# Two chained attention blocks on eight cores: the second attention's additions queued behind its filler matmuls, its row-sum matmuls two steps later, own buffers for the last head's contexts, first weights and last store in quarters

**Trace summary.** One profiled execution on the slowest core, in us unless ns is written; L12 is line 12 of the kernel. 1 busy time (PEld: TensorE's weight loads), 2 busy tenths in 40 slices (PEclk: granted clock), 3 DMA queues, 4 the chain that ended last, 5 costly groups with the idle time before them and its releaser, 6 DMA issues.

```text
span 2015.9 us, 30299 instructions; the slowest of 8 cores (2009.9 to 2015.9 us)
## 1 busy us (share of the span) xinstructions
PE 1916.7 (95%) x10286; PEld 993.2 (49%) x10286; DVE 1130.0 (56%) x1974; ACT 966.4 (48%) x1331; POOL 244.0 (12%) x360
## 2 busy tenths in 40 slices
PE   6999999999899999999999999999999999899997
PEld 2444455544444444646546464464645546344443
DVE  0389899988834642254545555555554545543433
ACT  0388888888733433144443535344354443532221
POOL 2011111111141540000000000000000000100000
PEclk9999999999999999999999999999999999999999
DMA  9522212221796974212222223222132210394752
GB/s 153 109 43 53 51 45 64 43 53 43 118 192 177 287 212 112 42 22 42 53 42 39 42 38 61 46 35 46 29 61 43 53 38 12 69 202 112 219 188 84
DMA packets 89255, 170.01 MB, mean 84 GB/s; under 512 B 39320, under 2 KB 55824, under 8 KB 79888
## 3 DMA queue, kind: packets, MB, share of 16 engines
q0 software_dynamic: 27168, 59.77, 19.2%
q1 hardware_dynamic: 61792, 107.77, 18.6%
q10 hardware_dynamic: 144, 0.52, 0.1%
HBM read 185.62 MB, written 33.80 MB: 109 GB/s over the span
## 4 chain that ended last, share of the span: by engine, by line
PE 89%; DVE 3%; DMA 3%; issue 2%; ACT 2%; POOL 1%; DVEq 0%; SPq 0%; ACTq 0%; POOLq 0%
PE pj L309 30%; PE s_ps L428 11%; PE c_ps L650 11%; PE pj L1126 11%; PE s_ps L928 10%; PE pj L928 5%; PE c_ps L928 3%; PE l_ps L928 2%; PE s_ps L798 1%; PE l_ps L562 1%; DMA ws<-wq 1%; ACT pt L440 1%; DMA z<-x_res 1%; PE pj L393 1%; PE pj L629 0%
## 5 line engine op out<-in xcount | busy, mean ns | idle before, releaser
L440 ACT ACTIVATE pt<-s_ps,mbias 128x1024 bf16<-128x1024 f32 (+2 forms) x640 | 631.1, 989 | 500.5 <-PE s_ps L428 380.5
L309 PE MATMUL pj<-bufA,ws 128*128 128x512 bf16 x2048 | 489.3, 384 | 12.1 <-DVE mbias L410 9.5
L650 PE MATMUL c_ps<-pt,v 128*128 128x512 bf16 (+3 forms) x1280 | 341.4, 349 | 8.8 <-ACT cf L663 7.4
L309 PEld LDWEIGHTS pj<-bufA,ws 128*128 128x128 bf16 x2048 | 199.6, 99 | 249.4 <-issue 27.9
L497 DVE TENSOR_TENSOR acc<-acc,pt 128x1024 f32<-128x1024 f32 x180 | 219.9, 1222 | 94.6 <-ACT pt L440 91.1
L1126 PE MATMUL pj<-wv,bufA 128*128 128x256 bf16 x2048 | 241.6, 274 | 10.6 <-DVE mbias L410 10.0
L309 PE MATMUL pj<-bufB,ws 128*128 128x512 bf16 x896 | 244.2, 380 | 0.1
L448 POOL TENSOR_SCALAR_AFFINE_SELECT pt<-pt 128x256 bf16<-128x256 bf16 x256 | 120.8, 473 | 931.2 <-ACT pt L440 916.8
L1126 PEld LDWEIGHTS pj<-wv,bufA 128*128 128x128 bf16 x2048 | 199.5, 98 | 50.7 <-issue 13.1
L650 PEld LDWEIGHTS c_ps<-pt,v 128*128 128x128 bf16 x1280 | 124.5, 98 | 145.7 <-issue 23.8
L956 ACT ACTIVATE sqs<-z 128x512 f32<-128x512 f32 x128 | 80.5, 629 | 237.0 <-DVE z L951 227.9
(11 more groups left out here) (136 smaller groups left out, 1813.4 us busy)
## 6 DMA issues: line engine op xcount, KB each, us to landing
rb<-rr_res SPq DMA_DIRECT2D x116, 256.0 KB, 4.0
ws<-wqk POOLq DMA_DIRECT2D x32, 512.0 KB, 6.1
z<-x SPq DMA_DIRECT2D x16, 1024.0 KB, 6.6
x_res<-z SPq DMA_DIRECT2D x16, 1024.0 KB, 7.2
z<-x_res SPq DMA_DIRECT2D x16, 1024.0 KB, 6.7
out<-z SPq DMA_DIRECT2D x15, 1024.0 KB, 8.7
bufB<-xT POOLq DMA_DIRECT2D x16, 512.0 KB, 37.1
ws<-wq POOLq DMA_DIRECT2D x16, 512.0 KB, 5.6
```

The costliest lines, as they stand in the source:

```text
L309: tok = P.pe(lambda t, c=c, b=b: t.matmul(pj[b][:, :], lhs(c), rhs(c), start=(c == 0), stop=(c == NCH - 1)), waits=wt, inc=(c == NCH - 1))
L440: self.exp_tok[g] = P.ac(lambda s: s.activation(pt[:, 0:n], sp[:, 0:n], AF.Exp, bias=mbias[h % 2][:, :]), waits=[self.s_tok[g], self.mb_ok ...
L650: last = t.matmul(c_ps[:, q0:q0 + n], self.vbuf(h)[:, c * 128:(c + 1) * 128], pt[:, o:o + n], start=(beg and n_ == 0), stop=(end and n_ == 1))
```

**Timings so far.**

| | before |
|---|---|
| time, median of 3 runs | 2015.5 us (2014.95 to 2017.12) |
| the profiled execution | 2017.47 us |
| its span on the slowest core, core 4 | 2015.9 us |
| spans of the eight cores | 2009.9 to 2015.9 us |
| TensorE busy | 1916.7 us (95%) |
| VectorE busy | 1130.0 us (56%) |
| ScalarE busy | 966.4 us (48%) |
| TensorE's share of the chain that ended last | 89% |

**Computes.**

```python
def block1(x):                       # 16 query heads, one key/value head
    qkv = x @ Wqkv.T + b
    q, k, v = split(qkv)             # 2048, 128, 128 columns
    p = softmax(causal(q_h @ k.T / sqrt(128)))      # for each head h
    return concat_h(p @ v) @ out_w.T + out_b

def block2(x):                       # keys and values for each head
    q, k, v = split(x @ (Wa * col_scale))           # 120 + 8 columns a head
    # w_rec > 0.1 swaps the last 8 columns of q and k of a head
    p = softmax(causal(q_h @ k_h.T / sqrt(128)))
    return concat_h(p @ v_h) @ Wp

x = layernorm(x + block1(x))
x = layernorm(x + block2(x))
```

**Modification.** Only the second attention has a tile for the transposition (`turned`). There, `add_up` (the sums of the next step, and the transposition at the end of a window) is now called after the filler of the step and no longer before it. The cast to l4hi and the subtraction to l4lo are emitted right after the last window's transposition. The matmul that uses them comes at step 21, that is step 1 of the next head, where it was step 19; the reciprocal moves from step 1 to 2, and the loads and multiplications that follow it are one step later each. In the last head the contexts of windows 1 and 2 are copied to rb2[0] and tr2, and no longer wait for one of the five buffers. At the start wk1, wv1 and the first window of x are loaded in interleaved quarters. The last tile's normalisation and store are cut in four parts on two queues, where there were two.

```diff
-    tok_wk = P.dma("gpsimd", "lwk", wk1[:, :], wq_d[16, :, :])
-    tok_wv = P.dma("gpsimd", "lwv", wv1[:, :], wq_d[17, :, :])
-    load_x(0, 4)
+    tok_wk, tok_wv = [], []
+    for i in range(4):
+        sl = slice(i * 512, (i + 1) * 512)
+        tok_wk.append(P.dma("gpsimd", f"lwk{i}", wk1[:, sl], wq_d[16, :, sl]))
+        tok_wv.append(P.dma("gpsimd", f"lwv{i}", wv1[:, sl], wq_d[17, :, sl]))
+        load_x(0, 4, [i])
...
         def turn(self, w):
...
+            if w == NW - 1:
+                t = P.ve(lambda v: v.tensor_copy(l4hi[:, :], l4[:, :]),
+                         waits=[self.turn_ok, self.hl_free[0]])
+                self.l4_ok = P.ve(lambda v: v.tensor_sub(l4lo[:, :], l4[:, :], l4hi[:, :]),
+                                  waits=[t])
 
         def lsum_turned(self, h):
 
-            t1 = P.ve(lambda v: v.tensor_copy(l4hi[:, :], l4[:, :]),
-                      waits=[self.turn_ok, self.hl_free[0]])
-            t2 = P.ve(lambda v: v.tensor_sub(l4lo[:, :], l4[:, :], l4hi[:, :]), waits=[t1])
-            self.l4_ok = t2
...
-            self.l_tok[h] = P.pe(mm, waits=[t2, tok_quads, self.r_tok.get(h - 1), bank_free[7]])
+            self.l_tok[h] = P.pe(mm, waits=[self.l4_ok, tok_quads, self.r_tok.get(h - 1), bank_free[7]])
...
+        def cbuf(self, h, w):
+
+            if h == H - 1 and self.cf_last[w] is not None:
+                return self.cf_last[w], None
+            m = (h * NW + w) % len(self.cf)
+            return self.cf[m], m
...
             if end:
-                m = (h * NW + w) % len(self.cf)
-                cf = self.cf[m]
+                cf, m = self.cbuf(h, w)
+                free = [self.cf_free[m]] if m is not None else \
+                    [self.turn_ok, self.norm_tok[(H - 3, NW - 1)]]
                 self.c_free = P.ac(lambda s: s.copy(cf[:, :], c_ps[:, :]),
-                                   waits=[t, self.cf_free[m]])
+                                   waits=[t] + free)
...
+        def add_up(self, g, n, todo):
+            for what, hh, w in todo:
+                if what == "split" and not self.turned:
+                    self.split_hi(w)
+            if g + 1 < n:
+                self.sums(g + 1)
+            for what, hh, w in todo:
+                if what == "split":
+                    (self.turn if self.turned else self.split_lo)(w)
+
         def run(self, target):
...
                 todo = plan.get(g, [])
-                early = self.fold_out or self.turned
-                if not early and g + 1 < n:
-                    self.sums(g + 1)
-                for what, hh, w in todo:
-                    if what == "split" and not self.turned:
-                        self.split_hi(w)
-                if early and g + 1 < n:
-                    self.sums(g + 1)
-                for what, hh, w in todo:
-                    if what == "split":
-                        (self.turn if self.turned else self.split_lo)(w)
+                if not self.turned:
+                    self.add_up(g, n, todo)
...
                 self.feed(target(h, i))
+                if self.turned:
+                    self.add_up(g, n, todo)
                 if g > 0:
                     self.values(g - 1)
...
-                for half in (0, 1):
-                    zh = z[:, half * (D // 2):(half + 1) * (D // 2)]
+                for part in range(4):
+                    zh = z[:, part * (D // 4):(part + 1) * (D // 4)]
...
-                    finish_part(j, z, t, half)
+                    finish_part(j, z, t, part)
...
     at2 = Att("a2", H, lambda h: k2[h % 2], lambda h: q2[h % 2], lambda h: v2[h % 3], bufB, pt2,
-              acc2, f2, False, [], [], cf2, rb2, rl2, r42, (0, 4, 10, 18), (0, 0, 0, 19), 1,
-              (2, 4, 6, 8), (4, 6, 8, 10), tr2)
+              acc2, f2, False, [], [], cf2, rb2, rl2, r42, (0, 4, 10, 18), (0, 0, 0, 21), 2,
+              (3, 5, 7, 9), (5, 7, 9, 11), tr2, [None, rb2[0], tr2, None])
...
-    def finish2_part(j, z, tok, half):
-        o = half * (D // 2)
-        stored.append(P.dma("sync" if half == 0 else "scalar", f"sl{half}",
-                            out_d[j * 128:(j + 1) * 128, o:o + D // 2], z[:, o:o + D // 2],
+    def finish2_part(j, z, tok, part):
+        o = part * (D // 4)
+        stored.append(P.dma("sync" if part % 2 == 0 else "scalar", f"sl{part}",
+                            out_d[j * 128:(j + 1) * 128, o:o + D // 4], z[:, o:o + D // 4],
                             waits=[tok]))
```

More of the change, by code:

```diff
@@ L260, in build_program, with load_x @@
     tok_x = {}
-    def load_x(w, parts):
+    def load_x(w, parts, which=None):
         n = NCH // parts
-        for i in range(parts):
+        for i in which or range(parts):
             t = P.dma("gpsimd", f"xt{w}_{i}", xT3[:, w, i * n:(i + 1) * n, :],
@@ L326, in __init__ @@
         def __init__(self, tag, row0, kbuf, qbuf, vbuf, ctx, pt, acc, fold, fold_out, hi, lo,
-                     cf, rb, rb_own, r4, split_at, l_at, r_at, bc_at, norm_at, turned=None):
+                     cf, rb, rb_own, r4, split_at, l_at, r_at, bc_at, norm_at, turned=None,
+                     cf_last=None):
             self.tag, self.row0 = tag, row0
@@ L338, in __init__ @@
             self.turn_ok, self.l4_ok = None, None
+            self.cf_last = cf_last or [None] * NW
             self.kbuf, self.qbuf, self.vbuf, self.ctx = kbuf, qbuf, vbuf, ctx
@@ L611, in norm @@
                 self.rb_free[n] = t
-            self.cf_free[m] = t
+            if m is not None:
+                self.cf_free[m] = t
             self.norm_tok[(h, w)] = t
@@ L791, in build_program @@
     set_free = [[None] * 4, [None] * 4]
-    start_w = [(wk1, tok_wk), (wv1, tok_wv), (ws[0], ws_tok[0]), (ws[1], ws_tok[1])]
+    start_w = [(wk1, tok_wk), (wv1, tok_wv), (ws[0], [ws_tok[0]] * 4), (ws[1], [ws_tok[1]] * 4)]
     vt_ok = {}
@@ L799, in start_mm @@
                                        start=(c == 0), stop=(c == NCH - 1)),
-                    waits=[tw, tok_x[(w, c)]] + ([set_free[w % 2][kind]] if c == 0 else []),
+                    waits=[tw[c // 4], tok_x[(w, c)]] + ([set_free[w % 2][kind]] if c == 0 else []),
                     inc=(c == NCH - 1))
```

**Outcome.** Faster: a run takes 2.6% less time than it did.

The kernel with the change takes 1963.4 us (median); the kernel before took 2015.9 us beside it. The ratio is 0.9739, 95% interval 0.9722 to 0.9756: faster by 52.5 us. Some executions of every kernel have a die that runs at a lower clock throughout and are some per cent longer; all times and ratios here leave these out. The profiled execution took 1963.73 us, its slowest core spans 1962.2 us, and TensorE is busy for 1894.5 us of it, 97%.

What follows compares the result with a forecast made beforehand. TensorE was taken as the bound in the second attention, losing time only in short stalls. Terms 26 + 11 + 4 + 5 + 0.5 gave about 46 us, counted as 43: 2015.5 - 43, about 1972 us, range 1958 to 1992.

Steps and rivals of the forecast that it cites:

- The row sums' matmul: Second attention, 15 heads: emitting cast and subtraction earlier and the matmul two steps later removes 26 of 27.1 us of stalls.
- The wait for mbias: Second attention's filler matmuls: with the additions behind the filler, waits for the new shift lose 11 of 19.5 us.
- a stall of 1.3 us should shrink to about 0.55 us: Filler matmuls waiting for mbias: each stall shrinks this far, with 0.28 us estimated for reduction and hand-overs.
- The clock: Second attention: some 10 us of full speed are missing; with fewer pauses half, 5 us, may come back.
- Own room for the last head's contexts: Last head: the wait for copies out of c_ps, at most 7.4 us, ends; 4 us counted, VectorE still behind transfers.
- The first weights in quarters: Kernel start: gives nothing, as TensorE runs on from the arrival of ws behind the same bytes in either order.
- The last store in quarters: End of the kernel: the store in quarters gives perhaps 0.5 us.
- The other side: Second attention: filler's copies and blends hold additions, exponentials 0.2 us late in 300 steps, about 2029 us; slower by over 0.2%: 0.04.

**Why the prediction was right, and which of its terms were too small.**

Forecast were 1972 us and a gain of 43 us, from the waits of the profile before; measured were 1963.4 us and 52.5 us. The mechanism is the one that was forecast, waits behind the additions and the clock behind the waits. That the sum came so near is in part luck: three gains were too small (7 us for mbias, 5 for the clock, and 4.6 us that the list of waits hides), and part of it was taken back by terms that were too large or at nothing (own room, the first weights, the waits of the last head).

**The main cause.** In the second attention's first 15 heads TensorE no longer stands still for small results of VectorE that were queued behind the additions, and as a result it is no longer put down to 1.2 GHz afterwards. These heads take 851.0 us where they took 906.3 us, 55.2 us less, on the mean of eight cores. On the slowest core, where it is 56.3 us, the parts add up: 41.3 us are waits of these heads in the list of before (23.0 for the row sums' l4lo, 18.3 for mbias), 10.2 us are the granted clock, which from 850 us on is now 1.00 throughout, and about 4.6 us are hidden in the list itself (an estimate: a matmul of 512 columns is shown as 379 ns, but in a row they start 0.216 us apart, so each of the 28 pauses costs 0.16 us more than the idle time shown). That is 56.1 us. The sum holds to about 1 us only: 0.7 of the 10.2 us fell into the pauses themselves, and 1.7 us of clock that this core lost ahead of 850 us before the change are left out.

**The row sums' matmul** was to lose 26 of its 27.1 us of waits. It lost all 27.1. But only 23.0 of them lay in the 15 heads. The other 4.1 us lay at the start of the last head, where TensorE now waits 2.4 us for exponentials, which themselves wait for mbias (1.8 us of it); with the sums' part alone (cast and subtraction earlier, matmul two steps later) the wait there was 5.1 us, and the last head took 40.5 us where it had taken 39.9.

**The wait for mbias** was to lose 11 of 19.5 us, since the reduction and its hand-overs would still stand in the way: the step "a stall of 1.3 us should shrink to about 0.55 us". This term was too small: 18.3 us went. Before, VectorE had the additions, their fold, the transposition (L533) and its reduction (L535) to do first (start us, us, engine, line, operation, count, and in brackets the wait; core 4):

```profile
895.39 0.22 PE L407 MATMUL pj<-ident,mhat 128*128 128x128 bf16 x1
...
897.55 1.03 PE L309 MATMUL pj<-bufA,ws 128*128 128x512 bf16 x4
898.09 0.71 DVE L533 STREAM_TRANSPOSE tr<-acc 128x512 f32<-128x512 f32 x1
898.91 0.69 DVE L535 TENSOR_REDUCE l<-tr 128x16 f32<-128x512 f32 x1
899.51 0.28 DVE L410 TENSOR_REDUCE mbias<-pj 128x1 f32<-128x128 f32 x1
...
899.94 1.02 PE L309 MATMUL pj<-bufA,ws 128*128 128x512 bf16 x4 [1.36 <-DVE mbias L410]
```

The timeline of the changed kernel on core 4 around such a reduction shows what it left out:

```profile
897.74 0.22 PE L413 MATMUL pj<-ident,mhat 128*128 128x128 bf16 x1
897.74 1.02 PEld L312 LDWEIGHTS pj<-bufA,ws 128*128 128x128 bf16 x6
897.80 1.46 PE L312 MATMUL pj<-bufA,ws 128*128 128x512 bf16 x6
898.10 0.28 DVE L416 TENSOR_REDUCE mbias<-pj 128x1 f32<-128x128 f32 x1
...
899.09 0.59 PE L664 MATMUL c_ps<-pt,v 128*128 128x512 bf16 x2
899.26 0.28 DVE L513 TENSOR_TENSOR acc<-acc,pt 128x128 f32<-128x128 f32 x1
```

The product for the shift (L413) goes into one of two banks, and the filler's group in the other bank is still running: six more of its matmuls follow at once, 1.46 us. The reduction is done at 898.38 us, well before another group needs the bank, and ahead of the additions of that step (L513 is the last of them). The list of before counted only what was left of the wait when that group had ended.

**The clock** was to give back half of some 10 us, 5 us. It gave back all 10.4 us that the heads had lost, and all of it only since both kinds of pause went. With the sums' part alone the kernel took 1994.5 to 1999.4 us, and the heads still lost 6.4 us of clock; with the additions behind the filler alone it took 1999.1 and 2000.8 us, and they lost 11.3 us. The parts alone save 25.8 and 19.2 us in the heads, and 55.2 us at once. The Trainium skill's page "TensorE: Matmul & The Clock Gate" says in Part 1 that the throttled clock is the default and that activity releases it; the trace agrees: in the kernel with the sums' part alone, matmuls without a gap run at a granted clock of 0.50 behind a pause, from 1021.0 to 1024.4 us, and go on at 1.00.

**Own room for the last head's contexts** was to give 4 us; the last head got 1.0 us shorter. The mechanism is there: without own room the changed kernel took 1967.6 to 1969.1 us, and its last head 42.3 us where it takes 38.9. But without own room the last head of the changed kernel is 2.4 us longer than before the change, so most of the 3.4 us only makes up for other parts of the change; for which, no run shows. On the slowest core it went into a longer wait. The chain of waits of the changed kernel there, from 1690 us on, names it:

```profile
1690.74 18.68 DMA bufA<-wp
1709.84 1.05 PE l_ps L775 x3
```

The load of wp can start when the last filler has been through TensorE, and takes 18.7 us; TensorE reached its first use 4.6 us too early. On this core the last head took 41.1 us before and 41.2 us after.

**The first weights in quarters** were to give nothing, "behind the same bytes in either order". The bytes are the same, the transfers are not. The DMA view of the changed kernel's first 60 us on core 4:

```profile
DMA packets 3770, 9.09 MB, mean 151 GB/s; under 512 B 793, under 2 KB 1817, under 8 KB 3769
```

Before it was 2976 packets for 9.35 MB, 704 of them under 2 KB. TensorE starts at 11.3 us where it started at 15.4, but then stands still for 2.4, 1.9 and 3.7 us between the quarters. The last quarter of x was there at 28.2 us and not at 24.9, and the granted clock between 30 and 35 us was 0.57 where it was 1.00. The first scores came 3.1 us later on the mean of eight cores, the second attention 2.4 us later. With the loads whole again, the first scores came 2.2 us earlier and the time was 1963.5 to 1964.5 us, no shorter, so this cost is shown for its stage and not for the whole. The Trainium skill's page "DMA: Bandwidth & Descriptors" advises in its rules for kernel authors to coalesce many small transfers into one large one. The trace goes the same way, with the 3.3 us above, though a quarter of a weight is still a transfer of 128 KB.

**The last store in quarters** was to give 0.5 us. From the start of the last matmul to the end of the span it is 12.7 us on core 4, where it was 12.9; no run separates it.

**The other side**, additions held up by the filler until the exponentials come late, did not happen. TensorE's wait for exponentials is 5.1 us where it was 2.7; the 2.4 us more lie in the last head, and none in the 15 heads, where from 850 us on the only wait left in the list is one of 1.7 us for a weight blend.

**What to carry to other kernels.**

Where the bound engine hands a small job to a busier queue and needs the answer back, emit that job ahead of the long ones in that queue, or ask for the answer later. Add to such pauses what the clock costs behind them, and do not expect all of it back before the last kind of pause in that stretch is gone. Before a load at the start is cut finer, look at the packets and at what arrives last, not at the bytes.

**What the runs showed of the hardware that was not expected.**

In the kernel before with only the cast, the subtraction and the sums' matmul moved, a single pause of 1.99 us (core 1, until 1019.7 us) in a stretch where TensorE was otherwise busy without a gap was followed by a fall of the granted clock to 0.50, 1.2 GHz, from 1021.0 to 1024.4 us. That is 1.7 us of work at full clock, nearly as much as the pause itself. The clock fell only 1.3 us after the pause had ended, with matmuls running. Not every such pause was followed by a fall: each core had seven in the 15 heads, and the clock fell behind three of them on five cores and behind five on the other three. Pauses of 1.36 us alone, in the kernel with only the additions moved, were followed by none.
